# Rotary by a VectorE shuffle, a context turned by the host, values by token rows, and a reordered preparation, in a four-layer transformer kernel

## What was changed

Four things change. Layer 3's queries and keys have one product only, and VectorE swaps the halves within each 32 partitions with a shuffle before it multiplies by cosine and sine. A turned copy of the context comes from the host as one more input, and its product and its copy are gone. The value product is two matmuls over 128 token rows, and its copy four instructions over 64 partitions and 128 columns each. In the preparation the mask loads go from ScalarE's queue to SyncE's, ScalarE makes some of the tables, and the sums of biases stand among the tables rather than behind them. All of PLACES and SPOTS have other numbers (not shown).

```diff
+HALVES_SWAPPED = [i ^ 16 for i in range(32)]
...
+        on_act = [n for n, (_, _, _, _, one) in enumerate(tables) if not one and n > 14 and n % 3 != 1]
+        pass_at, rows_at = len(tables) - 7, len(tables) - 3
...
                 for G in groups:
                     sp.dma_start(G.x[:], token_rows(x_rows, G.n)).then_inc(x_in, 16)
+                    sp.dma_start(G.cT[:], io["ctxT"][G.n]).then_inc(turned_in, 16)
                     sp.dma_start(G.ctx[:], token_rows(c_rows, G.n)).then_inc(ctx_in, 16)
...
+                with nc.allow_non_contiguous_dma("masks by sequence"):
+                    for G in groups:
+                        for b2 in range(2):
+                            sp.dma_start(*mask_rows(G, b2)).then_inc(masks_in, 16)
                 sp.wait_ge(route_out, 16)
...
-                sp.wait_ge(route_in, 32)
...
-                with nc.allow_non_contiguous_dma("masks by sequence"):
-                    for G in groups:
-                        for b2 in range(2):
-                            act.dma_start(*mask_rows(G, b2)).then_inc(masks_in, 16)
+                for n, (m, w, rhs, b, one) in enumerate(tables):
+                    if n in on_act:
+                        act.wait_ge(*done("table product", n))
+                        act.activation(table[0:w.shape[-1], m, :], bank[n % 4][0:w.shape[-1], 0:B], ACT.Identity, bias=b)\
+                            .then_inc(*tick("act", ("table", n)))
...
-        def pe_turn_in(pe, G):
...
-            for t in range(TT):
-                ins = pe.transpose(b[:, t * 128:(t + 1) * 128], G.ctx[:, t, :], ident)
-            ins.then_inc(*tick("pe", ("mm", (G.n, "in"))))
...
         def pe_values(pe, G, tag, src, w):
 
             b = claim(pe, (G.n, tag, "v"))
-            parity = w.rearrange("f (g e d) -> f g e d", e=2, d=HD)
-            for b2 in range(2):
-                for p in range(TT):
-                    tok, a = (2 * p + b2) * S, (b2 * TT + p) * S
-                    for e in range(2):
-                        ins = pe.matmul(b[S * e:S * e + S, a:a + S].rearrange("k (g d) -> k g d", d=HD), src[:, tok:tok + S],
-                                        parity[:, :, e, :], start=True, stop=True)
+            for p in range(TT):
+                ins = pe.matmul(b[:, p * 128:(p + 1) * 128], src[:, p * 128:(p + 1) * 128], w, start=True, stop=True)
...
-            src = tile(name)[:, 0:T].rearrange("k (h d) -> k h d", d=HD)
-            dst = G.vb[:].rearrange("k b p m o i s -> k (b p m o) i s")
-            for e in range(2):
-                end = [("free", name), ("vb", G.n, tag)] if e else []
-                act.activation(dst[S * e:S * e + S, :, HD * e:HD * e + HD, 0], src[S * e:S * e + S], ACT.Copy).then_inc(*tick("act", *end))
+            src = tile(name)[:, 0:T].rearrange("k (p h e d) -> k p h e d", p=TT, e=2, d=HD)
+            dst = G.vb[:].rearrange("k b p m o i s -> k b p (m o) i s")
+            for b2 in range(2):
+                for e in range(2):
+                    end = [("free", name), ("vb", G.n, tag)] if b2 and e else []
+                    act.activation(dst[S * e:S * e + S, b2, :, :, HD * e:HD * e + HD, 0], src[S * b2:S * b2 + S, :, :, e, :], ACT.Copy)\
+                        .then_inc(*tick("act", *end))
...
         def dve_rotary(dve, G, tag, n, dst, name):
...
-            both = (G.n, tag, n)
-            dve.wait_ge(*done("mm", both))
-            dve.tensor_tensor(seqs(dst[:]), seqs(tile(both)[:, 0:T]), wide(K_COS), ALU.mult).then_inc(*tick("dve", ("cos", G.n, tag, n)))
-            dve.tensor_tensor(seqs(G.rot[:]), seqs(tile(both)[:, T:2 * T]), wide(K_SIN), ALU.mult)\
-                .then_inc(*tick("dve", ("free", both), ("sin", G.n, tag, n)))
+            src = (G.n, tag, n)
+            dve.wait_ge(*done("mm", src))
+            dve.stream_shuffle(G.rot[:], tile(src)[:, 0:T], HALVES_SWAPPED).then_inc(*tick("dve", ("swapped", G.n, tag, n)))
+            dve.tensor_tensor(seqs(dst[:]), seqs(tile(src)[:, 0:T]), wide(K_COS), ALU.mult)\
+                .then_inc(*tick("dve", ("free", src), ("cos", G.n, tag, n)))
+            dve.wait_ge(*done("swapped", G.n, tag, n))
+            dve.tensor_tensor(seqs(G.rot[:]), seqs(G.rot[:]), wide(K_SIN), ALU.mult).then_inc(*tick("dve", ("sin", G.n, tag, n)))
             dve.wait_ge(*done("sin", G.n, tag, n))
             dve.tensor_tensor(dst[:], dst[:], G.rot[:], ALU.add).then_inc(*tick("dve", (name, G.n, tag)))
...
-                put_turned(G, "q", tag, L, wq, w["rot"][:, 2 * cross, :], [before], G.xn, ready)
+                put_product(G, "q" + tag, (tag, "q"), PE_MM, [(wq, G.xn[:])], before, wait=[ready], layer=L)
...
-                put_turned(G, "k", tag, L, wk, w["rot"][:, 2 * cross + 1, :], before, src, ready)
+                put_product(G, "k" + tag, (tag, "k"), PE_MM, [(wk, src[:])], *before, wait=[ready], layer=L)
...
                 sp.dma_start(G.ctx[:], token_rows(c_rows, n)).then_inc(ctx_loaded[G.stream], 16)
+                sp.wait_ge(*done("mm", (n - NS, "3x", "k")))
+                sp.wait_ge(*done("mm", (n - NS, "3x", "v")))
+                sp.dma_start(G.cT[:], io["ctxT"][n]).then_inc(turned_loaded[G.stream], 16)
...
-            put(G, "in", "pe", 2 * PE_TURN, lambda pe: pe_turn_in(pe, G), *(["loadc", (n - NS, "x3")] if n >= NS else []), takes=[(("in",), 1)])
-            put(G, "c in", "act", ACT_256, lambda act: act_out(act, G, ("in",), G.cT[:], 0.0, ("c", n)), "in", gives=[("in",)])
...
+    out["ctxT"] = np.ascontiguousarray(w["ctx_1024"].reshape(NG, T, D).transpose(0, 2, 1))
```

More of the change, by code:

```diff
@@ L608, in build @@
         ctx_loaded = [sem(f"next_ctx_loaded_{n}") for n in range(NS)]
+        turned_loaded = [sem(f"next_turned_ctx_loaded_{n}") for n in range(NS)]
         mask_loaded = [sem(f"next_mask_loaded_{n}") for n in range(NS)]
@@ L618, in build @@
         x_in, ctx_in, masks_in = sem("first_x_loaded"), sem("first_ctx_loaded"), sem("first_masks_loaded")
+        turned_in = sem("first_turned_ctx_loaded")
         route_out, route_in = sem("route_table_written"), sem("route_table_spread")
-        nums = [s.num for s in (*sems.values(), *stored, *x_loaded, *ctx_loaded, *mask_loaded, *probs_out, *probs_in, *keys_in, *parted)]
+        nums = [s.num for s in (*sems.values(), *stored, *x_loaded, *ctx_loaded, *turned_loaded, *mask_loaded, *probs_out, *probs_in, *keys_in, *parted)]
         assert sorted(nums) == list(range(min(nums), max(nums) + 1))
@@ L700, in _ @@
                 for n, (m, w, rhs, _, _) in enumerate(tables):
+                    if n == pass_at:
+                        pe.wait_ge(projs_in, 16)
+                        for i, (pw, v, _) in enumerate(passed):
+                            ins = pe.matmul(bank[7][:, 2 * i:2 * i + 1], pw[:, 0, :], v, start=True, stop=True)
+                        ins.then_inc(*tick("pe", ("passed",)))
+                    if n == rows_at:
+                        pe.wait_ge(*done("biases passed"))
+                        pe.wait_ge(*done("route seq"))
+                        for i, name in enumerate(("L1_xcond_ca_proj_b", "L2_xcond_b_cproj", "L3_xcond_ffn_b2")):
+                            ins = pe.matmul(bank[7][:, (i + 1) * D:(i + 2) * D], col(name).broadcast_to((128, 128)), ident, start=True, stop=True)
+                        ins.then_inc(*tick("pe", ("bias rows",)))
                     if n == from_mods:
@@ L708, in _ @@
                         pe_fold(pe, n)
-                pe.wait_ge(projs_in, 16)
-                for n, (w, v, _) in enumerate(passed):
-                    ins = pe.matmul(bank[7][:, 2 * n:2 * n + 1], w[:, 0, :], v, start=True, stop=True)
-                ins.then_inc(*tick("pe", ("passed",)))
-                pe.wait_ge(*done("biases passed"))
-                pe.wait_ge(*done("route seq"))
-                for n, name in enumerate(("L1_xcond_ca_proj_b", "L2_xcond_b_cproj", "L3_xcond_ffn_b2")):
-                    ins = pe.matmul(bank[7][:, (n + 1) * D:(n + 2) * D], col(name).broadcast_to((128, 128)), ident, start=True, stop=True)
-                ins.then_inc(*tick("pe", ("bias rows",)))
             @block.scalar
@@ L755, in _ @@
                 for n, (m, w, rhs, b, one) in enumerate(tables):
+                    if n == pass_at + 1:
+                        dve.wait_ge(*done("passed"))
+                        for i, (_, _, pb) in enumerate(passed):
+                            ins = dve.tensor_tensor(pb, pb, bank[7][:, 2 * i:2 * i + 1], ALU.add)
+                        ins.then_inc(*tick("dve", ("biases passed",)))
+                    if n in on_act:
+                        continue
                     dve.wait_ge(*done("table product", n))
@@ L759, in _ @@
                         .then_inc(*tick("dve", ("table", n)))
-                dve.wait_ge(*done("passed"))
-                for n, (_, _, b) in enumerate(passed):
-                    ins = dve.tensor_tensor(b, b, bank[7][:, 2 * n:2 * n + 1], ALU.add)
```

(44 more changed lines are left out.)

## The program it belongs to

```python
def _L0_xcond_ref(...):                     # layer 0
    k = prototype_bank @ Wk                 # the context, of every sequence
    v = prototype_bank @ Wv
    ...
def _L2_xcond_ref(x, c, context, ...):      # layers 1 and 2, in outline
    qkv = x_norm @ W_qkv + b_qkv
    q, k, v = jnp.split(qkv, 3, axis=-1)
    ...
    attn_w = jax.nn.softmax(jnp.einsum('bhqd,bhkd->bhqk', q, k) * scale, axis=-1)
    attn_out = jnp.einsum('bhqk,bhkd->bhqd', attn_w, v)
    ...
def _rope(t):                               # layer 3: on q and k of both attentions
    ...
    t1, t2 = (t[..., :half], t[..., half:])
    return jnp.concatenate([t1 * cos - t2 * sin, t2 * cos + t1 * sin], axis=-1)
```

## The kernel as it stood

| | |
|---|---|
| median of 3 runs | 2361.85 us (2357.19 to 2364.32) |
| the profiled execution | 2360.13 us, span 2358.3 us |
| TensorE busy (matmul) | 2183.4 us, 93% of the span |
| ScalarE busy | 1992.9 us, 85% |
| VectorE busy | 1941.1 us, 82% |
| GpSimd busy | 840.3 us, 36% |
| chain that ended last | TensorE 49%, ScalarE 24%, VectorE 17% |
| ScalarE's queue issues mask loads | from 23.93 us, 8 merged in 5.24 us |
| first matmul of the layers | 30.76 us |

### Profiler output for the unedited kernel

One profiled execution on the slowest core, in us unless ns is written; L12 is line 12 of the kernel. 1 busy time (PEld: TensorE's weight loads), 2 busy tenths in 40 slices (PEclk: granted clock), 3 DMA queues, 4 the chain that ended last, 5 costly groups with the idle time before them and its releaser, 6 DMA issues.

```text
span 2358.3 us, 78148 instructions
## 1 busy us (share of the span) xinstructions
PE 2183.4 (93%) x31356; PEld 1745.8 (74%) x31356; DVE 1941.1 (82%) x4304; ACT 1992.9 (85%) x4421; POOL 840.3 (36%) x1006
## 2 busy tenths in 40 slices
PE   6988999999999999999999999999999999999875
PEld 5766777777777777777777777777778777787664
DVE  5777888888888888889888888888888988889763
ACT  4887988889888888988888998888988888888864
POOL 2233432334343333344343433333333333334321
PEclk9999999999999999999999999999999999999997
DMA  4011111111111111011111111110111111111010
GB/s 157 28 45 34 36 39 40 47 37 47 42 37 46 41 40 39 32 55 38 41 52 34 38 45 48 40 48 31 38 46 38 40 46 40 35 41 37 32 35 24
DMA packets 116737, 100.82 MB, mean 43 GB/s; under 512 B 24417, under 2 KB 111393, under 8 KB 116001
## 3 DMA queue, kind: packets, MB, share of 16 engines
q1 hardware_dynamic: 113936, 95.37, 12.4%
q10 hardware_dynamic: 2448, 0.45, 0.1%
HBM read 28.55 MB, written 4.29 MB: 14 GB/s over the span
## 4 chain that ended last, share of the span: by engine, by line
PE 49%; ACT 24%; DVE 17%; issue 3%; POOL 2%; DMA 2%; SPq 0%; DVEq 0%; POOLq 0%; ACTq 0%
PE psum L828 10%; PE psum L870 8%; PE psum L805 7%; PE psum L855 6%; DVE mx L1075 5%; PE psum L886 5%; DVE wide L1077 5%; ACT xn L968 4%; ACT wide L996 4%; ACT wide L1429 3%; PE psum L900 3%; PE psum L959 2%; ACT L905 2%; PE psum L839 2%; ACT L1429 2%
## 5 line engine op out<-in xcount | busy, mean ns | idle before, releaser
L1051 POOL TENSOR_SCALAR km<-kT,konst 128x256 f32<-128x256 f32 x384 | 357.8, 943 | 376.3 <-ACT kT L910 187.9
L1075 DVE TENSOR_REDUCE mx<-psum 128x16 f32<-128x1024 f32 x320 | 388.8, 1215 | 62.0 <-PE psum L855 60.2
L996 ACT ACTIVATE wide<-psum 128x1024 f32<-128x1024 f32 x384 | 386.1, 1017 | 43.5 <-PE psum L870 41.7
L870 PE MATMUL psum<-konst,wide 128*128 128x128 f32 x3072 | 403.1, 275 | 19.4 <-DVE wide L1077 16.6
L1077 DVE TENSOR_TENSOR wide<-psum,mx 128x1024 f32<-128x1024 f32 x320 | 391.7, 1224 | 11.0
L870 PEld LDWEIGHTS psum<-konst,wide 128*128 128x128 f32 x3072 | 347.4, 141 | 66.6 <-DVE wide L1077 34.3
L1084 POOL TENSOR_TENSOR qT<-wide 128x256 f32<-128x256 f32 x192 | 153.1, 798 | 616.2 <-ACT wide L1019 580.8
L950 POOL TENSOR_SCALAR wide<-x,mv,rstd 128x128 f32<-128x128 f32 x256 | 205.0, 807 | 443.7 <-ACT rstd L933 434.0
L828 PE MATMUL psum<-xn,layer 128*128 128x256 f32 x1152 | 300.2, 393 | 18.1 <-ACT xn L968 15.4
L968 ACT ACTIVATE xn<-psum,table 128x64 f32<-128x64 f32 x896 | 287.6, 406 | 29.6 <-PE psum L959 27.7
L828 PEld LDWEIGHTS psum<-xn,layer 128*128 128x128 f32 x1152 | 207.2, 193 | 65.1 <-ACT xn L968 24.3
(11 more groups left out here) (157 smaller groups left out, 4146.6 us busy)
## 6 DMA issues: line engine op xcount, KB each, us to landing
wide<-wide SPq DMA_DIRECT2D x384, 128.0 KB, 2.1
wide<-probs_by_expert SPq DMA_DIRECT2D x32, 384.0 KB, 3.4
km<-kT SPq DMA_DIRECT2D x384, 32.0 KB, 1.8
x<-in_x_dram SPq DMA_DIRECT2D x32, 128.0 KB, 2.4
ctx<-in_ctx_dram SPq DMA_DIRECT2D x32, 128.0 KB, 2.3
out_dram<-x SPq DMA_DIRECT2D x32, 128.0 KB, 2.1
layer<-in_layer_dram SPq DMA_DIRECT2D x2, 896.0 KB, 6.8
layer<-in_layer_dram SPq DMA_DIRECT2D x1, 1280.0 KB, 10.3
```

Source lines behind the costliest of these rows:

```text
L870: ins = pe.transpose(b[:, p, t:t + 128], G.ss[:, 2 * c + rr, a:a + 128], ident)
L996: act.activation(G.pT[:, c].rearrange("k p h q -> k p (h q)"), two_banks(name), ACT.Exp, scale=SCALE)\
L1051: pool.tensor_scalar(G.km[:, j, :], G.kT[:], konst[:, K_OWN + j:K_OWN + j + 1], None, ALU.mult)\
L1075: dve.tensor_reduce(top, heads(s), AX_X, ALU.max).then_inc(*tick("dve", ("max", G.n, tag, c)))
```

## Expected

The prediction took TensorE to bound the part changed: 81 us of its work plus 3 us of preparation made 84 us, less 28 us lost to waiting and added work, a 56 us gain to 2305 us, range 2268 to 2345 us.

## Timing with the edit

New time over old: 1.0033, so close to no change.

The kernel after takes 2367.23 us (median of 20 runs, 2362.79 to 2373.7), the kernel before beside it 2360.16 us (20 runs): ratio 1.0033, 95% interval 1.0025 to 1.0041. It is slower by 7 us. A gain of 56 us was forecast.

What follows compares the result with a forecast made beforehand.

Steps and rivals of the forecast that it cites:

- a microsecond of TensorE was taken as a microsecond of the whole: In the layers and preparation: all 84 us saved lie on the path if nothing else fills it.
- TensorE bounds this part: Between 200 and 1200 us: TensorE busy 950 of 1000 us, VectorE 857, ScalarE 869; the last-ending chain mostly TensorE's products.
- 81 us of its work: TensorE's saving: 55 us of second rotary matmuls, 19 us of values products, 7 us of turning the context.
- a third of the gain lost: Three engines near one another wait more, and rotary and value copies lengthen each group's chain: 28 of 84 us lost.
- +58 us of copies: ScalarE's value copies: four at 277 ns instead of two at 404 ns, before subtracting 12 us of context copies.
- +53 us of shuffles: VectorE's 128 added rotary shuffles, each bounded by the 413 ns of a product of the same size.
- The rival that was named: Four value copies stay at 404 ns each; ScalarE gains 143 us, is 95% busy, sets the order; 2375 us; slower overall 0.07.
- The preparation: Before the layers' first matmul: mask loads, ending at 29.2 us, leave ScalarE's queue and tables are shared out; 3 us gained.

## Review

### Why the prediction was wrong

**The cause of the outcome.** The change made the kernel 7 us slower because TensorE's smaller load was worth little, and the work put on ScalarE and VectorE for it cost slightly more. With the value copy put back to two instructions and the shuffle taken out, the kernel after took 2335.4 us, 25 us less than the kernel before: that is what TensorE's cut (70 us of busy time in that run), the 12 us of context copies that left ScalarE, the new order and the changed preparation are worth together. The copies and the shuffle cost 32 us on top: 12 us each when the other is present, 32 us when both are taken out. 32 - 25 is the 7 us that were measured. Why a microsecond of TensorE is worth so little is only in part known (below).

**The step that failed: a microsecond of TensorE was taken as a microsecond of the whole.** The prediction read TensorE's 950 of 1000 us, and a chain that ran half through it, as "TensorE bounds this part", counted 81 us of its work plus 3 us as the gain, and took off a third. From the kernel before with only the second rotary product taken away, 55 us of TensorE, came 5.4 us, a tenth. With all of TensorE's cut in the old order it was 9.7 us. The reading was wrong in two ways.

First, the busy time held the overlapping tails of matmuls. The kernel before shows on its page, in its groups, and in its chain that ended last:

```profile
PE 2183.4 (93%) x31356; PEld 1745.8 (74%) x31356; DVE 1941.1 (82%) x4304; ACT 1992.9 (85%) x4421; POOL 840.3 (36%) x1006
...
L870 PE MATMUL psum<-konst,wide 128*128 128x128 f32 x3072 | 403.1, 275 | 19.4 <-DVE wide L1077 16.6
L828 PE MATMUL psum<-xn,layer 128*128 128x256 f32 x1152 | 300.2, 393 | 18.1 <-ACT xn L968 15.4
...
1001.49 1.03 PE psum L886 x64
1004.68 0.87 PE psum L870 x8
1005.77 1.05 PE psum L855 x32
```

A fp32 instruction of 256 columns shows some 390 ns and adds 0.216 us to a run of them; by 0.109 us for one of 128 columns, the 3072 transposes of the attention (L870) take 335 us where their line shows 403 us. Priced in this way, with 0.033 and 0.016 us for an instruction of the small products in L855 and L886 and 0.034 us for one of the old value product (1.08 us for 32), all of TensorE's instructions come to about 1970 us, an estimate from these rows and the counts: 84% of the span, no more than ScalarE's 85%. So 95% busy did not mean that only 5% was left. The Trainium skill warns of this share in "Perfetto Trace Analysis", section "Identifying the Most-Contended Engine": because matmuls are pipelined, the matmul busy share is not a good measure of how close TensorE is to its limit, and the arithmetic done and the weight-load share are to be used instead. The weight-load share (PEld) was 74% here. The Trainium skill then has the engine of the highest occupancy optimised first, by which ScalarE's 85% would come first. The runs agree that TensorE wasn't the one, but with 78 us of ScalarE taken out of the kernel before the gain was 7.2 us, so ScalarE wasn't the one either.

Second, the chain of waits is one chain of several. With the rotary product gone, TensorE's share of it fell from 49% to 38%, ScalarE's rose from 24% to 31% and VectorE's from 17% to 22%, and the whole was 5.4 us shorter. So the time of a piece on that chain is no measure of what a cut of it brings.

**The step that failed next: added work was taken as a third of the gain lost.** The prediction added up +58 us of copies and +53 us of shuffles and took 28 of the 84 us off for them. The sizes were nearly right: +63 us of copies and +57.5 us of shuffles. TensorE's busy time fell by 62 us, where the prediction had 81 us by what its instructions add to a run. What the added work cost was not: with the order of the pieces as in the kernel before, the copies and the shuffle cost 54 us (2404.2 us with them, 2348.0 us without, each against the kernel before beside it). In the new order they cost 32 us. The new order itself, of which the prediction said nothing, gained 37 us with the added work and 15 us without it.

**The rival that was named** (ScalarE filled by copies as dear as before, 2375 us) came near in time but not in cause: a half-size copy took 284 ns, not 404 ns, and ScalarE was 87% busy, not 95%.

**The preparation** was counted as 3 us and gave 0.2 us: the first matmul of the layers started at 30.58 instead of 30.76 us, since two other things now ended where the mask loads had ended, at 29.17 us: VectorE's last copy at 29.16 us and, on the queue that the mask loads went to, SyncE's last issue at 29.22 us. Which of the two held the start isn't shown.

**What stays open.** What holds the kernel before isn't settled. Taking away 55 us of TensorE, 78 us of ScalarE or 59 us of VectorE brought 5.4, 7.2 and 4.5 us, and all three at once 19.6 us, about the sum; so no single engine holds it, nor do the three jointly in the sense that relieving all sets the time free. It may be that the length of one group's own chain counts, since at most seven groups follow one another in the same buffers: by that, an estimate from the rows (pieces in a group, us of one, seven groups), the rotary product would be worth at most 4 x 0.43 x 7 = 12 us, the copy 6 x 0.404 x 7 = 17 us and the addition 4 x 0.46 x 7 = 13 us, and each gave a third to a half of that. But the copies and the shuffle cost 54 us in the old order, while the same estimate gives them at most 6 x 0.33 x 7 + 4 x 0.45 x 7 = 26 us, so it can't be all. A run with more groups in flight was not tried.

TensorE's clock is a rival that no run separates. Its granted mean was 0.986 of full speed in the median run of the kernel after, and 0.992 to 0.993 in the kernel before. In the profiled executions, by stretches of 20 us between 220 and 2100 us, it stayed at 1.00 in the kernel before and fell to 0.91 twice in the kernel after: once TensorE had been busy for 0.42 us of the 2 us from 628 us, and from 632 to 634 us it was granted 0.50, its lower level of 1.2 GHz. Most of what the clock lost lay before 220 and after 2100 us in both kernels. The run without the added copies and the shuffle had 0.9875 and was still 25 us faster than the kernel before, so the clock does not decide the outcome alone; what it took of the 7 us isn't shown.

### What to carry to other kernels

Before moving work from an engine that looks full to others, price a microsecond of it: take the work away alone and time it; here 55 us of a "95% busy" TensorE were worth 5.4 us. In this kernel, whose order on each engine is fixed, the price of work depended on whether it came on top of what the kernel before had: in one and the same order, about 120 us added to ScalarE and VectorE cost 54 us, while cuts of the existing work brought a tenth of their length. So a gain measured by taking work away does not price work that is added. Here about 120 us of new work on two engines, for 62 to 81 us saved on the third, lost 44 us in the old order and 7 us in the new one. A change that comes with a new order should therefore be timed in both orders, with the added work and without it, since the order can hide or make the difference (37 us here).

### What the runs showed of the hardware

A ScalarE copy from PSUM of 64 partitions takes 404 ns for 256 columns and 284 ns for 128, so halving the columns saves 120 ns of 404 and splitting a copy in two costs 164 ns here (the shorter copies also read their source in another order). VectorE's shuffle of 128x256 fp32 from PSUM takes 449 ns, a little more than a product of two operands of that size with one in PSUM (413 ns), and the product with both operands in SBUF takes 441 ns.
